# Linear attention's scan: rounded high and low parts, outer products kept in PSUM, tokens added on TensorE, and a new order of the work

**Profiler page.** One profiled execution on the slowest core, in us unless ns is written; L12 is line 12 of the kernel. 1 busy time (PEld: TensorE's weight loads), 2 busy tenths in 40 slices (PEclk: granted clock), 3 DMA queues, 4 the chain that ended last, 5 costly groups with the idle time before them and its releaser, 6 DMA issues. The chain is left out here.

```text
span 1392.2 us, 26466 instructions
## 1 busy us (share of the span) xinstructions
PE 1207.3 (87%) x7852; PEld 787.3 (57%) x7852; DVE 1059.6 (76%) x2671; ACT 874.5 (63%) x2293; POOL 843.2 (61%) x774
## 2 busy tenths in 40 slices
PE   7799999946849996598699999997978999999797
PEld 4333444324538885243467776774646777677465
DVE  6699899967958995565588888874658888887564
ACT  5423333225626653176599898986648989899673
POOL 0343445307744666413688787886568888888663
PEclk9899999967979999699799999999989999999999
DMA  4610000003321221500000000000000000000002
GB/s 130 226 48 0 1 0 0 0 13 110 107 88 40 70 74 37 185 0 1 24 1 3 2 1 2 1 2 1 1 24 2 3 2 1 2 0 1 1 1 61
DMA packets 35042, 44.16 MB, mean 32 GB/s; under 512 B 5620, under 2 KB 24977, under 8 KB 34912
## 3 DMA queue, kind: packets, MB, share of 16 engines
q1 hardware_dynamic: 30304, 34.27, 7.6%
q0 software_dynamic: 4608, 8.47, 1.9%
HBM read 22.65 MB, written 21.12 MB: 31 GB/s over the span
## 5 line engine op out<-in xcount | busy, mean ns | idle before, releaser
L2113 DVE TENSOR_TENSOR R<-bank,tab 128x1024 f32<-128x1024 f32 x128 | 155.7, 1224 | 72.3 <-ACT sq L2023 71.3
L2057 ACT ACTIVATE W<-W,nm 128x128 f32<-128x128 f32 x512 | 198.3, 394 | 0.4
L1811 POOL TENSOR_TENSOR R<-R 128x512 f32<-128x512 f32 x128 | 161.4, 1283 | 17.4 <-DVE R L2113 17.4
L2136 DVE CUSTOM_DVE_ANT_0 W<-bank,mask_q,rn 128x128 f32<-128x128 f32 x512 | 147.1, 343 | 17.7 <-PE bank L1932 14.0
L1826 POOL TENSOR_TENSOR W<-W,rden 128x512 f32<-128x512 f32 x128 | 132.6, 1042 | 37.5 <-DVE rden L2143 32.6
L1321 POOL DMA_INDIRECT expert_rows<-Yt,xin x80 | 82.6, 1032 | 67.9 <-DVE Yt L1294 49.9
L1021 POOL DMA_INDIRECT expert_slots<-tok_rows,dst x64 | 67.8, 1060 | 66.4 <-ACT tok_rows L1045 45.3
L2057 ACT ACTIVATION_READ_ACCUMULATOR W<-W,nm 128x1 f32 x512 | 98.8, 193 | 0.0
L2041 ACT ACTIVATE QK<-bank 128x512 f32<-128x512 f32 x128 | 75.0, 586 | 35.1 <-PE bank L1907 33.8
L710 DVE TENSOR_TENSOR_SCAN S<-beta,U 128x512 f32<-128x512 f32 x64 | 93.4, 1481 | 0.0
L1957 PE MATMUL bank<-PT,VA 128*64 128x128 f32 (+1 forms) x1024 | 85.8, 261 | 6.1 <-ACT PT L2065 5.2
(11 more groups left out here) (349 smaller groups left out, 3481.0 us busy)
## 6 DMA issues: line engine op xcount, KB each, us to landing
expert_slots<-empty SPq DMA_DIRECT2D x8, 650.0 KB, 6.3
xin<-expert_slots SPq DMA_DIRECT2D x8, 650.0 KB
expert_rows<-empty SPq DMA_DIRECT2D x8, 512.0 KB, 6.7
pair_rows<-expert_rows SPq DMA_DIRECT2D x16, 256.0 KB, 4.1
expert_raw<-w1e_dram SPq DMA_DIRECT2D x9, 256.0 KB, 3.1
expert_raw<-w2e_dram SPq DMA_DIRECT2D x9, 256.0 KB, 3.2
tok<-x_dram SPq DMA_DIRECT2D x8, 256.0 KB, 5.1
out_dram<-tok_out SPq DMA_DIRECT2D x8, 256.0 KB, 2.5
```

The source lines that it names most:

```text
L1811: nc.gpsimd.tensor_tensor(halves[:, :, 0, :, z, :], halves[:, :, 0, :, z, :], halves[:, :, 1, :, 1 - z, :], ALU.add).then_inc(summed, 1)
L2057: m = nc.scalar.activation(x, x, ACT.Exp, scale=-1.0, bias=nm[:, p % RING, j:j + 1], accum_out=den[:, p % RING, j:j + 1])
L2113: nc.vector.tensor_tensor(R[:, i, qk, :, :].rearrange("p c (h d) -> p c h d", d=DH), x, y.to_broadcast([P, 2, HEADS, DH]), ALU.mult).then_ ...
L2136: m = nc.vector.tensor_tensor_reduce(W[:, p % RING, j * P:(j + 1) * P], ps[BS[i]][:, cols], k.const["mask_q"][:, cols], rn[:, par, 2 * s + ...
```

**Old kernel.**

| | before |
|---|---|
| time, median of 3 runs | 1394.96 us (1391.7 to 1396.49) |
| profiled execution: time, span | 1394.11 us, 1392.2 us |
| busy over the span | PE 87%, DVE 76%, ACT 63%, POOL 61% |
| L710, the scans of `S`, all 64 | 93.4 us busy, mean 1481 ns |
| L722, the residual on DVE, 8 | 6.0 us busy, mean 745 ns |
| L815, L822, L831, L827 on POOL | means 1693, 1666, 1396, 1645 to 1793 ns |

**Reference program.**

```python
phi_q = elu(q) + 1;  phi_k = elu(k) + 1            # q, k after rotation
def step(carry, xs):
    S, K = carry
    K = K * bt[..., None] + pk[:, :, None, :]
    S = S * bt[..., None, None] + pk[:, :, None, :, None] * vt[:, :, None, None, :]
    num = einsum('bhd,bhmdc->bhmc', pq, S)
    den = einsum('bhd,bhmd->bhm', pq, K) + EPS
    y = sum(num / den[..., None] * mt[..., None], axis=2)
    return ((S, K), y)
...
y = ys @ Wout.T + bout
z = x + y
out = (z - mean(z)) / sqrt(var(z) + 1e-5) * ln_g + ln_b
```

**Change tried.** The spread products read their moving operand as two rounded (F32R) parts, high and low, in place of one fp32 operand; the sum of the two parts is built up in the bank. ACT makes each high part, POOL the low one by a subtraction. The outer product is written back into its PSUM bank, and the scans read it there; so a query's spread product into that bank waits for the two scans of it. TensorE adds the tokens into the output bank with a product with the identity, and ACT copies that bank out with its bias, which DVE did before with the tokens added. The order on every engine is new.

```diff
-            U = [buf(f"U{d}") for d in range(D0)]
-            share = [buf(f"phq_share{m}") for m in range(M0)]
+            rounded = lambda n, shape: k.sb(n, shape, F32R, ctx)
+            spread = rounded("spread_r", [P, D0, P])
+            phk_parts = [rounded(f"phk_{part}", [P, CH]) for part in ("hi", "lo")]
+            share_parts = [[rounded(f"phq_share_{part}{m}", [P, CH]) for m in range(M0)] for part in ("hi", "lo")]
...
                 def keys_spread(c, d):
-                    pe.wait_ge(phi, 2 * c + 1)
+                    pe.wait_ge(phk_lo, c + 1)
...
-                    nc.tensor.matmul(ps[BV + d][:], w["spread"][:, d, :], phk[:], start=True, stop=True).then_inc(u_mm, 1)
+                    for part in range(2):
+                        m = nc.tensor.matmul(ps[BV + d][:], spread[:, d, :], phk_parts[part][:], start=(part == 0), stop=(part == 1))
+                    m.then_inc(u_mm, 1)
...
                 def queries_spread(c, i):
-                    pe.wait_ge(shared, 2 * c + i % 2 + 1)
+                    pe.wait_ge(share_lo, 2 * c + i % 2 + 1)
                     if i < 4:
-                        pe.wait_ge(u_done, 4 * c + i + 1)
+                        pe.wait_ge(s_scan, NS * c + 2 * i + 2)
...
-                    nc.tensor.matmul(ps[BV + i % 4][:], w["spread"][:, i // 2, :], share[i % 2][:],
-                                     start=True, stop=True).then_inc(p_mm, 1)
+                    for part in range(2):
+                        m = nc.tensor.matmul(ps[BV + i % 4][:], spread[:, i // 2, :], share_parts[part][i % 2][:],
+                                             start=(part == 0), stop=(part == 1))
+                    m.then_inc(p_mm, 1)
...
+                def summed_tokens(c):
+                    nc.tensor.matmul(ps[BO][:], k.const["ident"][:], k.H[:, chunk(c)], start=False, stop=False)
...
+                def share_high(c, m):                                   # ACT
+                    nc.scalar.activation(share_parts[0][m][:], mixed[m][:], ACT.Copy).then_inc(share_hi, 1)
+                def key_high(c):
+                    nc.scalar.activation(phk_parts[0][:], phk[:], ACT.Copy).then_inc(phk_hi, 1)
+                def residual(c):
+                    nc.scalar.activation(z[:], ps[BO][:], ACT.Identity, bias=bout[:, 0:1]).then_inc(z_done, 1)
...
-                    nc.vector.tensor_tensor(U[d][:], ps[BV + d][:], vs[c % 2][:], ALU.mult).then_inc(u_done, 1)
+                    nc.vector.tensor_tensor(ps[BV + d][:], ps[BV + d][:], vs[c % 2][:], ALU.mult).then_inc(u_done, 1)
...
-                    nc.vector.tensor_tensor_scan(S[i][:], beta[i % 2][:, chunk(c)], U[i // 2][:], 0.0,
+                    nc.vector.tensor_tensor_scan(S[i][:], beta[i % 2][:, chunk(c)], ps[BV + i // 2][:], 0.0,
...
-                def residual(c):                                        # DVE
-                    nc.vector.scalar_tensor_tensor(z[:], ps[BO][:], bout[:, 0:1], k.H[:, chunk(c)], ALU.add, ALU.add).then_inc(z_done, 1)
...
+                def share_low(c, m):                                    # POOL
+                    nc.gpsimd.tensor_tensor(share_parts[1][m][:], mixed[m][:], share_parts[0][m][:].bitcast(F32),
+                                            ALU.subtract).then_inc(share_lo, 1)
+                def key_low(c):
+                    nc.gpsimd.tensor_tensor(phk_parts[1][:], phk[:], phk_parts[0][:].bitcast(F32), ALU.subtract).then_inc(phk_lo, 1)
```

More of the change, by code:

```diff
@@ L428, in linear_attention @@
             (k_mm, q_mm, v_mm, u_mm, den_mm, p_mm, sum_mm, rot, rope_sum, exped, plus1, phi, v_sb, k_scan, u_done, s_scan,
-             t_done, kp_done, ln_den, rden, shared, mixed_r, eps_set) = map(sem, (
+             t_done, kp_done, ln_den, rden, shared, mixed_r, eps_set, spread_r, phk_hi, phk_lo, share_hi, share_lo) = map(sem, (
                  "k_mm", "q_mm", "v_mm", "u_mm", "den_mm", "p_mm", "sum_mm", "rot", "rope_sum", "exped", "plus1", "phi", "v_sb",
-                 "k_scan", "u_done", "s_scan", "t_done", "kp_done", "ln_den", "rden", "phq_shared", "phq_mixed", "deps_set"))
+                 "k_scan", "u_done", "s_scan", "t_done", "kp_done", "ln_den", "rden", "phq_shared", "phq_mixed", "deps_set",
+                 "spread_made", "phk_hi", "phk_lo", "share_hi", "share_lo"))
             (z_done, squared1, var1, logged1, rstd1, scaled, biased, resid, centred2, squared2, var2, logged2, rstd2,
@@ L474, in keys_spread @@
                 def keys_spread(c, d):
-                    pe.wait_ge(phi, 2 * c + 1)
+                    pe.wait_ge(phk_lo, c + 1)
                     if c > 0:
                         pe.wait_ge(t_done, NS * (c - 1) + d + 5)
-                    nc.tensor.matmul(ps[BV + d][:], w["spread"][:, d, :], phk[:], start=True, stop=True).then_inc(u_mm, 1)
+                    for part in range(2):
+                        m = nc.tensor.matmul(ps[BV + d][:], spread[:, d, :], phk_parts[part][:], start=(part == 0), stop=(part == 1))
+                    m.then_inc(u_mm, 1)
                 def denominator(c, m):
                     if m == 0:
-                        pe.wait_ge(v_sb, c + 1)
                         if c > 1:
                             pe.wait_ge(logged2, c - 1)
+                        else:
+                            pe.wait_ge(v_sb, c + 1)
                     else:
@@ L509, in z_variance @@
                     elif c + 1 < NCH:
-                        pe.wait_ge(ln_den, 2 * (c + 2))
+                        pe.wait_ge(ln_den, 2 * NCH)
                     else:
@@ L546, in x_variance @@
                     nc.tensor.matmul(ps[BR][:], k.const["mean"][:], sq2[:], start=True, stop=True).then_inc(var2, 1)
+                pe.wait_ge(spread_r, 1)
                 for c in range(-1, NCH + 1):
                     last, now, more = 0 < c, 0 <= c < NCH, c + 1 < NCH
+                    if last:
+                        summed(c - 1, 4)
+                    if now:
+                        denominator(c, 1)
+                    if last:
+                        summed(c - 1, 5)
+                        summed(c - 1, 6)
                     if more:
                         keys(c + 1)
[L552 to L558, removed]
                         keys_swapped(c + 1)
                     if now:
-                        denominator(c, 1)
                         keys_spread(c, 3)
+                    if last:
+                        summed(c - 1, 7)
                     if more:
                         values(c + 1)
+                        queries(c + 1)
                     if now:
                         queries_spread(c, 0)
-                        queries_spread(c, 1)
                     if last:
                         z_variance(c - 1)
-                    if more:
-                        queries(c + 1)
                     if now:
+                        queries_spread(c, 1)
                         queries_spread(c, 2)
-                        queries_spread(c, 3)
+                    if 1 < c and c - 2 < EARLY // 4:
+                        router(c - 2)
+                    if now:
                         summed(c, 0)
                         summed(c, 1)
+                        summed(c, 2)
+                        queries_spread(c, 3)
                         queries_spread(c, 4)
-                        queries_spread(c, 5)
-                        summed(c, 2)
-                        summed(c, 3)
                     if last:
@@ L583, in _ @@
                     if now:
+                        queries_spread(c, 5)
+                        summed_tokens(c)
                         queries_spread(c, 6)
                         queries_spread(c, 7)
[L586 to L592, removed]
                     if more:
@@ L595, in _ @@
                         keys_spread(c + 1, 1)
+                    if last:
+                        x_variance(c - 1)
+                    if more:
+                        keys_spread(c + 1, 2)
+                    if now:
+                        summed(c, 3)
+                    if more:
+                        denominator(c + 1, 0)
                 pe.wait_ge(rot, 2 * NCH)
@@ L603, in _, with den_log @@
                 act.wait_ge(eps_set, 1)
-                def inverse(c, m):
+                def den_log(c, m):
                     act.wait_ge(den_mm, 2 * c + m + 1)
@@ L609, in inverse @@
                     nc.scalar.activation(lden[m][:], ps[BR][:], ACT.Ln, bias=deps[:, 0:1]).then_inc(ln_den, 1)
+                def inverse(c, m):
                     act.wait_ge(ln_den, 2 * c + m + 1)
                     nc.scalar.activation(lden[m][:], lden[m][:], ACT.Exp, scale=-1.0).then_inc(rden, 1)
+                def share_high(c, m):
+                    act.wait_ge(shared, 2 * c + m + 1)
+                    if c > 0:
+                        act.wait_ge(p_mm, NS * c + m - 1)
+                    nc.scalar.activation(share_parts[0][m][:], mixed[m][:], ACT.Copy).then_inc(share_hi, 1)
```

(102 more changed lines are left out.)

**After the run.** The kernel now needs 1.5% less time.

The changed kernel takes 1371.4 us (median of 4 runs, 1368.79 to 1377.89) against 1393.33 us for the kernel before in the same comparison. The ratio is 0.9847, with a 95% interval of 0.9814 to 0.988: 1.5% faster, by about 22 us. The profiled execution has a span of 1370.2 us, where the kernel before had 1392.2 us.

The account below looks back on a forecast made before the run. TensorE and VectorE were both taken as nearly full, with VectorE setting the new period at 25.2 us. Eight chunks save about 25 us, the first gives back 2: 1395 - 25 + 2 = 1372 us, range 1362 to 1386.

Parts of the forecast that it names:

- VectorE sets the period after the change: Loop over eight chunks: VectorE sets the period at 25.2 us, against TensorE's about 24 us of work a chunk.
- a scan with one operand in PSUM does not wait for GpSimd: VectorE's scans: one operand in PSUM escapes the SBUF conflict with POOL, where a scan takes 2.28 us instead of 1.21.
- TensorE's relief: TensorE, each chunk: twelve rounded spread products save 4.6 us, the token product gives 0.86 back: 3.7 us less.
- the size of VectorE's work: VectorE, each chunk: 28.3 - 0.75 - 2.2 + 0.5 = 25.8 us, less some idle time: 25.2 us.
- slower PSUM access and for key scans that meet GpSimd's longer work: VectorE, each chunk: an allowance of about 0.5 us taken off the expected saving.
- The saving on state scans: VectorE, each chunk: eight scans reading one operand from PSUM save up to 8 x 0.27 = 2.2 us.
- VectorE's idle time: VectorE, each chunk: some of its 1.5 us of idle time goes, taking 25.8 us to 25.2 us.
- GpSimd's added work: POOL, each chunk: gains roughly 4.5 us (ACT 2.6 us), for which both have room.
- the head of the loop: First chunk: gives back some 2 us, because the key parts are made before anything can be spread.
- the way to the other side: Loop: longer denominator chain and held banks stall TensorE and VectorE over 4 us a chunk, giving 1403 us; slower 0.05.

**Why the prediction was right, and which of its steps were off.**

**The cause of the 22 us.** Before the change both TensorE (27.69 us busy) and VectorE (26.15 us) nearly filled a chunk's 28.28 us, and VectorE waited 2.1 us of it. After it TensorE has 24.25 us of work, VectorE 25.95 us, VectorE waits 0.1 us, and the period is 26.05 us. That is 2.24 us for each steady chunk; six intervals from chunk to chunk gave 13.9 us. The other 7.4 us came in the first two chunks, 3.9 us of them as less work on VectorE, whose scans had met GpSimd most there, and 3.5 us as less waiting. Each part carries weight, as runs showed. With the spread products in fp32 again TensorE was busy for 40.00 of 40 us and the kernel took 1387.7 us. With the outer products in SBUF again it took 1409.5 us. With the residual's copy back on VectorE it took 1382.6 us. With the outer products kept in PSUM as the only part of the change, in the old order, it took 1463.2 us.

**Right: VectorE sets the period after the change.** Leaving out the product that adds the tokens, 0.86 us of TensorE's work a chunk, left the period at 26.04 us. Taking 1.08 us off one key scan (a scan for the denominators), by leaving out GpSimd's subtraction beside it, shortened the period by 1.06 us. That whole run took 1368.7 us, only 2.7 us less, as its first two chunks were slower by 1.5 us and the rest of the kernel by about 2 us.

**Right: a scan with one operand in PSUM does not wait for GpSimd.** The state scans went from 1481 ns in the mean to 1208 ns, also where GpSimd works beside them; with their operand back in SBUF and all else as after the change, those from one buffer took 2069 ns and those from the other 1426 ns. Before, a scan that started at 161.35 us beside GpSimd's rotation of the queries ended at 163.63 us, 1.09 us after that rotation had ended at 162.54 us. That is nearly a full scan's 1.21 us, so it had stood still until then. The Trainium skill, "SBUF — State Buffer", section "Who interferes with whom", says that a VectorE instruction with two SBUF inputs contends with a GpSimd instruction that reads SBUF, that this contention is an exclusive lock, and that an instruction with at most one SBUF input, outside the 2-port modes, does not contend. The traces agree, in both directions: with the outer products back in SBUF, GpSimd's subtractions for the queries took 2184 ns in place of 1276 ns.

**Right in kind, close in size: TensorE's relief.** The prediction took 3.7 us a chunk off its work; the window shows 27.69 - 24.25 = 3.4 us. An fp32 product is two instructions at 0.43 us, a rounded pair (high and low part) two at about 0.24 us. The Trainium skill, "FP8 and Floating Point Precision", section "TensorE Precision Notes", puts true fp32 at four passes through the array. One rounded instruction against a whole fp32 product is 0.24 against 0.86 us here, a ratio of 3.6. That is close to four if a rounded instruction counts as one pass, which is an assumption here.

**Off: the size of VectorE's work.** The prediction said a period of 25.2 us a chunk, from VectorE's work; it is 26.05. It put 0.5 us down for slower PSUM access and for key scans that meet GpSimd's longer work, and this is the term that was most wrong. The state scan from PSUM cost no more (1208 ns beside 1210 ns alone from SBUF before). The two key scans cost 2.30 + 2.03 us in place of 2.33 us for the pair, 2.0 us more. The saving on state scans was put at up to 2.2 us a chunk; in a steady chunk the durations of all eight, summed from the timelines, went from 11.03 to 9.50 us, 1.5 us less, because the mean of 1481 ns that it used is drawn up by the first chunks, while that chunk's is 1379 ns. Against that VectorE's idle time gave back 2.0 us where 0.6 us were counted. Together: 1.5 on state scans, 0.75 on the residual and 2.0 of idle time, less 2.0 on key scans, is about 2.3 us; measured 2.24 us.

**Off: GpSimd's added work.** The prediction gave GpSimd 4.5 us and ScalarE 2.6 us more a chunk; the windows show 1.5 us (12.82 to 14.35) and 2.15 us (9.98 to 12.13). GpSimd has three subtractions more, but its other instructions became shorter. Its divisions fell from 1665 to 1270 ns, and took 1693 ns with the outer products back in SBUF, so that is the scans' operand in PSUM. Its products of keys and queries fell from 1684 to 1276 ns and took 1276 ns in that run too, so that is the new order. Less conflict thus paid for most of the new work.

**Off: the head of the loop.** The prediction charged 2 us for making the key parts before anything can be spread. TensorE's first spread product did come 3.8 us later after the loop's start (11.07 in place of 7.27 us). But VectorE did the first key scan in that time, and its first outer product came at 12.62 in place of 13.50 us. By the end of the first two chunks the loop was 7.4 us ahead. That the forecast of 1372 us lies so near 1371.4 us is therefore partly luck, as errors cancel: about 7 us too many for the steady rate (8 x 2.24 = 17.9 us in place of 25), against 3.4 us that the stage gained beyond that rate (21.35 - 17.9), most of it in the head, and the 2 us charged there that were not paid.

**Not weighed: the order.** The prediction named banks that are held until both scans have read them only as a part of the way to the other side, with 1403 us. In the old order, with nothing else of the change, they went with about 9 us more a chunk (period 37.6 to 37.9 us against 28.29) and 1463.2 us in all. In the new order, with the spread products in fp32 as before but the banks held, the period was 27.69 us; in the full change VectorE waits 0.1 us of 26.05. So the new order took that danger away.

**Left open.** How much of the gain the order would bring by itself, without rounding and without the PSUM scans, was not tried. Nor is it known what lowers TensorE's clock in four of five periods when VectorE has the residual's copy to do as well. Outside this stage the spans of the runs differ by 1 to 4 us without a change there; what sets that was not looked into.

**What to carry to other kernels.**

When two engines fill a loop, read the window of one period for both: relief on one is capped by the other, and the new period is the busy time of the fuller one plus the waits that it keeps. An operand moved into PSUM can free VectorE and GpSimd from each other, but every instruction that still reads two SBUF operands inherits the conflict with whatever work is added to GpSimd. A bank that is kept longer is safe only if the consumer's product stands late enough in TensorE's queue; change the order with the buffer, not after it.

**What was not expected of the hardware.**

- A conflict lengthens both sides: GpSimd's 128x512 subtraction took 1276 ns beside scans that read one operand from PSUM, and 2184 ns beside scans that read both from SBUF.
- With the residual's copy back on VectorE, 0.65 us more work a chunk cost 1.65 us in four of five steady periods. In those the granted clock was 0.50 for about 3 us, and 0.94 in the mean. In the fifth TensorE had waited the same 1.86 us (1.20 us without that copy), the clock stayed at 1.00, and the cost was 0.65 us. In the windows of one period before and after the change, TensorE was idle for 0.6 and 1.8 us, and the clock stayed at 1.00 in both.
- A VectorE scan of 128x512 with one operand in PSUM, written beforehand by VectorE itself in the same bank, took 1208 ns, the same as 1210 ns from SBUF without GpSimd beside it.
